# The residual's inverse root in an attention block: made by VectorE in eleven small steps in place of one power on POOL

### What does this kernel compute?

```python
def _layernorm(x, axis=-1, eps=1e-05):
    m = jnp.mean(x, axis=axis, keepdims=True)
    v = jnp.var(x, axis=axis, keepdims=True)
    return (x - m) / jnp.sqrt(v + eps)

h = _L0_tok_ref(x, L0_tok_W, L0_tok_b, 16)        # (8, 512, 128)
h = h + _L0_attn_ref(_layernorm(h), ...)          # inside: x = _layernorm(h); a second norm of x; ... + x
h = h + _L0_ffn_ref(_layernorm(h), ...)           # 64 experts, 6 for a token
```

### Which lines change?

The second `inverse_root` of POOL's stage 1 and its semaphore go. In VectorE's `s1r` the root is made from the same variances: a first guess by a shift and a subtraction on the bits of the number, then three Newton steps of three instructions each. Every one of the eleven instructions waits on a semaphore for its own end before the next is issued.

```diff
+    guess, sq = sb("ln_guess", [P, TJ], I32), sb("ln_square", [P, TJ])
...
         def s1a(b, q):
             need(pool, norm[0], b)
             inverse_root(0, b, var_eps[0], rstd[0], 2 * TJ)
-            need(pool, resid_in, b * 2)
-            inverse_root(0, b, var_eps[0], rstd_r, TJ)
...
+        roots = [0]
+
+        def residual_root(b):
+
+            v, r, g, u = ve[0][:, 0:TJ], rs[0][:, 0:TJ], guess[:, :], sq[:, :]
+
+            def step(ins):
+                roots[0] += 1
+                ins.then_inc(root_step, 1)
+                dve.wait_ge(root_step, roots[0])
+
+            dve.wait_ge(var_eps[0], b + 1)
+            step(nc.vector.tensor_scalar(g, v.bitcast(I32), 1, None, ALU.logical_shift_right))
+            step(nc.vector.tensor_scalar(r.bitcast(I32), g, -1.0, float(0x5F3759DF), ALU.mult, ALU.add))
+            for newton in range(3):
+                step(nc.vector.tensor_tensor(u, r, r, ALU.mult))
+                step(nc.vector.scalar_tensor_tensor(out=u, in0=u, scalar=-0.5, in1=v, op0=ALU.mult, op1=ALU.mult))
+                step(nc.vector.scalar_tensor_tensor(out=r, in0=u, scalar=1.5, in1=r, op0=ALU.add, op1=ALU.mult))
+
         def s1r(b, q):
-            dve.wait_ge(rstd_r, b + 1)
+            residual_root(b)
             need(dve, resid, b)
             shift(0, b).then_inc(resid_in, 1)
             nc.vector.tensor_scalar(rp[0][:, :], rs[0][:, 0:TJ], 1.0, None, ALU.add).then_inc(resid_in, 1)
```

More of the change, by code:

```diff
@@ L666, in attend_and_route @@
     norm = [sem(f"ln{n}_norm") for n in range(3)]
-    rstd_r = sem("ln0_rstd_resid")
+    root_step = sem("ln0_root_step")
     ring_full, ring_used = sem("ring_full"), sem("ring_used")
```

### What did one profiled run look like?

The page is one execution under the profiler, slowest core; times in us unless marked ns, Lnnn a source line. Parts: engine busy times, 40 slices in busy tenths (PEclk is TensorE's granted clock), DMA queues, the critical chain, the costliest instruction groups (busy, mean ns, idle before and its releaser), DMA issues. The chain is left out here.

```text
span 1012.9 us, 17472 instructions
## 1 busy us (share of the span) xinstructions
PE 821.2 (81%) x3870; PEld 555.4 (55%) x3870; DVE 708.1 (70%) x2020; ACT 541.5 (53%) x1170; POOL 690.7 (68%) x734
## 2 busy tenths in 40 slices
PE   6999999999558788889879866238888887788738
PEld 3555555555234454546545534137777776666637
DVE  2999999999798879888898554614444444444448
ACT  3777777777256666766756542013333333333348
POOL 2999999999711127777777777727777777777720
PEclk9999999999769899999999888669999999998969
DMA  5443344333080001111111159124444444444269
GB/s 185 146 144 124 127 149 138 124 128 120 0 182 1 0 9 47 45 44 44 43 45 44 52 201 399 57 66 106 109 110 110 110 108 110 109 110 109 76 258 342
DMA packets 82458, 112.30 MB, mean 111 GB/s; under 512 B 12368, under 2 KB 53712, under 8 KB 81360
## 3 DMA queue, kind: packets, MB, share of 16 engines
q1 hardware_dynamic: 63952, 80.69, 25.3%
q0 software_dynamic: 13312, 28.47, 8.4%
q10 hardware_dynamic: 5120, 2.30, 1.2%
HBM read 76.28 MB, written 35.13 MB: 110 GB/s over the span
## 5 line engine op out<-in xcount | busy, mean ns | idle before, releaser
L1341 POOL DMA_INDIRECT ys<-wide,e_dest x224 | 214.5, 958 | 88.9 <-issue 57.0
L1027 POOL DMA_INDIRECT xs<-scatter_rows,r_slot_int x192 | 197.7, 1030 | 70.0 <-issue 52.7
L208 POOL TENSOR_TENSOR x_weighted<-x_T,x_exp 128x512 f32<-128x512 f32 x128 | 163.1, 1274 | 29.4 <-ACT x_exp L200 29.4
L162 PE MATMUL ps_logit<-x_T,tok_wT_sb 128*128 128x512 f32 x256 | 132.5, 600 | 0.0
L1370 PE MATMUL ps_out<-arena,wide 128*128 x384 | 104.1, 414 | 29.7 <-ACT half_x_hi L1406 20.7
L1414 ACT ACTIVATE wide<-ps_out 128x256 f32<-128x256 f32 x112 | 42.8, 383 | 130.2 <-PE ps_out L1370 104.9
L154 PEld LDWEIGHTS ps_xT<-ident,x_in 128*128 128x128 f32 x512 | 65.0, 143 | 77.0 <-issue 76.0
L180 ACT ACTIVATE x_T<-ps_xT 128x512 f32<-128x512 f32 x128 | 76.4, 597 | 54.4 <-PE ps_xT L154 54.4
L1370 PEld LDWEIGHTS ps_out<-arena,wide 128*128 128x128 f32 x384 | 72.9, 202 | 51.6 <-issue 43.1
L170 PE MATMUL ps_logit<-x_max_bias,x_minus 128*128 128x512 f32 x192 | 98.6, 595 | 0.9 <-ACT x_max_bias L187 0.9
L233 DVE TENSOR_REDUCE x_max<-ps_logit 128x32 f32<-128x512 f32 x128 | 87.5, 684 | 15.1 <-PE ps_logit L162 15.0
(11 more groups left out here) (252 smaller groups left out, 1804.5 us busy)
## 6 DMA issues: line engine op xcount, KB each, us to landing
x_in<-in_x SPq DMA_DIRECT2D x32, 1024.0 KB, 5.3
e_rows<-xs SPq DMA_DIRECT2D x192, 70.0 KB
arena<-ys SPq DMA_DIRECT2D x16, 768.0 KB, 15.1
arena<-in_gu SPq DMA_DIRECT2D x4, 2048.0 KB
xs<-p_zeros SPq DMA_DIRECT2D x4, 1120.0 KB, 13.2
arena<-in_down SPq DMA_DIRECT2D x4, 1024.0 KB
ys<-wide,e_dest POOLq DMA_INDIRECT x224
xs<-scatter_rows,r_slot_int POOLq DMA_INDIRECT x192
```

Source lines behind the costliest of these rows:

```text
L162: nc.tensor.matmul(psL[v % R][:, :], wT[:, :], xT[:, v, :], start=True, stop=True)\
L208: nc.gpsimd.tensor_tensor(xe[:, v % R, :], xT[:, v, :], ex[:, v % R, :], ALU.mult)\
L1027: nc.gpsimd.indirect_dma_start(out=xs, out_offset=bass.IndirectOffsetOnAxis(ap=sli[:, q, k:k + 1], axis=0), in_=rows[:, q, k // K, :], in_ ...
L1341: pool.indirect_dma_start(out=ys, out_offset=bass.IndirectOffsetOnAxis(ap=dest[:, q, n:n + 1], axis=0), in_=yb[:, q, n, :], in_offset=None ...
```

### How fast was the old version?

| What | Value |
|---|---|
| median of 3 runs | 1014.79 us |
| the profiled execution: its time, its span | 1014.75 us, 1012.9 us |
| busy, share of the span: PE, DVE, ACT, POOL | 81%, 70%, 53%, 68% |
| from 400 to 440 us: PE, DVE, ACT, POOL busy | 35.02, 35.16, 26.76, 31.55 us |
| granted TensorE clock from 400 to 440 us | 0.96 |
| L1003, POOL's powers, all 32 | 36.0 us busy, mean 1129 ns |

### What was expected?

VectorE, together with TensorE, was taken to set the attention stage's pace. To 1014.79 us came 17.6 us of steps, less about 2 us swallowed, the power's removal worth nearly nothing: 1030.5 us, 8 times in 10 between 1022 and 1036.

### Did it help?

The edit cost 1.8% of the run time.

The changed kernel takes 1029.62 us (median of 5 runs, 1028.88 to 1031.61) against 1014.79 us before: 14.8 us more, ratio 1.0177 with a 95% interval of [1.0154, 1.02]. The profiled execution took 1028.88 us.

What follows compares the result with a forecast made beforehand.

Steps and rivals of the forecast that it cites:

- That the power's removal is worth nothing: POOL, attention stage: dropping one power of about 1.04 us per batch gains nearly nothing, as nobody waited for the residual's root.
- the way to a faster kernel: VectorE's idle gaps swallow the root, POOL's shorter queue returns most of 4.9 us; near 1010 us; over 0.3% faster: 0.04.
- The price of the steps: VectorE, ahead of the shift: eleven dependent steps at 0.2 us, 2.2 us a batch, 17.6 us in eight batches.
- What VectorE's idle time swallows: VectorE's 4 to 5 idle us a batch, waits for TensorE and ScalarE, swallow a part: about 2 us in all.
- How the delay spreads: ScalarE, which waited 28.4 us for the plus one, takes on the delay and passes it to TensorE; no separate size.
- The sum: Whole kernel: 17.6 us of added steps less about 2 us swallowed, predicted as 1030.5 us.

### Why was the prediction right, and which of its steps missed?

The change moves the residual's root from POOL to VectorE, and the kernel became 14.8 us slower (1029.62 in place of 1014.79 us). The main cause is the time that the eleven dependent steps hold VectorE's in-order queue, 2.16 to 2.31 us in each of eight batches, at a point where VectorE has no idle time before or behind them. With the power taken from POOL and no root made at all, the kernel took 1012.41 us, ratio 0.9991 [0.9971, 1.0012]; so the loss comes with the steps.

- **That the power's removal is worth nothing** held. It was argued from the waits: nobody had waited for the residual's power. The run without any root shows it from one side, and the run with the steps in their place and the power put back on POOL as well from the other: 1031.21 us, ratio 1.0176 [1.0132, 1.0221] against 1.0177 for the change. Nor did POOL's shorter queue give back the 4.9 us that VectorE had waited for the power of the third norm, as the way to a faster kernel supposed: it waited 4.6 us.
- **The price of the steps**, 0.2 us each and 2.2 us a batch, was taken from small instructions of the kernel before that wait for each other and start 0.22 us apart. It measured 0.2 us and 2.16 to 2.31 us, 17.7 us in eight batches for the forecast 17.6. With one Newton step for three, 0.99 to 1.06 us a batch, the kernel took 1022.71 us.
- **What VectorE's idle time swallows** was put at about 2 us in all and came out at 1.9 in the profiled execution: of 17.7 us, 15.8 appear up to the last batch's factor. Its size was not worked out from a row, and the times do not settle it: 14.8 us by the medians would leave 2.9 us swallowed, 18.0 us by the ratio none. By batch the delay is uneven, 0.8 to 3.8 us from one batch to the next, which the flat forecast of some 2 us did not say. Why the idle gaps were no reserve is read from the waits: they are for ScalarE and TensorE, which themselves wait for VectorE, and from 345 to 560 us those for TensorE's hidden products of the experts were 7.0 us before and after. Only a gap that is met at its own place helps. With the steps moved right behind the statistics, into a wait for ScalarE of about 1 us, the kernel took 1022.68 us.
- **How the delay spreads** was only half foreseen. ScalarE waited 47.0 us for its factors in place of 28.4, as argued. That its late residual also holds the PSUM tile of TensorE's next transposes (12.9 us of waits in place of 1.0) was not. No run shows the time to hang on it: with POOL's power put back beside the steps that wait was 8.1 us and the time the same within the intervals, and with the steps run as dead work behind the factors, so that these were on time, it was 2.0 us and the kernel took 1041.93 us. That kernel also lost to TensorE's clock, but TensorE was busy only 10.7 us longer there, from the first batch's factor to the last's, where the stretch became 24.4 us longer than before the change.
- **The sum** makes 1014.79 + 17.6 - 2 = 1030.4 us, stated as 1030.5, for 1029.62 measured. That it is right to 1 us is in part luck: five executions of the kernel before spread over 2.6 us, the attention of the profiled execution began 1.5 us earlier than before the change, and the ratio of 1.0177 would put the changed kernel at 1032.8 us.

The forecast did not ask what part of the 0.2 us is work. With the steps spread between other instructions, each still waiting for the one before, the root cost 0.6 to 1.2 us a batch and the kernel took 1021.3 us.

### What carries over to other kernels?

A chain of small dependent instructions is priced by the spacing of its starts, here 0.2 us a step, not by its busy time or its elements; put long independent instructions between its links, and the same chain cost 0.95 us in place of 2.35 in one batch. Before work is moved off an engine, look who waited for it: POOL's power for the residual had no waiter, so there was nothing to gain, while the receiving engine had no gap at that point of its queue. Idle time of an in-order engine counts as room only at the place where it stands, and only if the work is put there.

### What did the runs show of the hardware?

A wait of a VectorE instruction for the one before it has a price: 128x4 instructions started 0.2 us apart with such a wait and 0.08 us apart without (the shift and the plus one). Behind a product of 128x512 and 0.75 us in the kernel before, an instruction that waits for it started 0.78 us later (421.07 to 421.85 us) and one that does not 0.67 us later (421.85 to 422.52), so the price is much the same, and it weighs where the tiles are small. The Trainium skill, "VectorE: DVE Perf Modes", section "The DRAIN you can't avoid", reports eight copies that took as long with a semaphore behind each as with one behind the last, and its section "Rules for kernel authors" advises to save instructions, not semaphores. On 128x4 tiles these runs differ: the same eleven instructions with the same waits cost 1.0 to 2.2 us a batch less where other work lay between them, and here the measurement decides.

The place of some 2.2 us of VectorE work in a batch went with a different clock of TensorE. With the steps behind the plus one, TensorE waited 4.58 us in one piece, the granted clock fell to 0.50 (1.2 GHz) and stood there for some 10 us, about 8 of them with TensorE at work again, pairs of matmuls took 2.02 in place of 1.14 us, and the kernel took 1041.93 us; with them ahead of the shift, and POOL's power kept in both, the idle time fell into two shorter waits and it took 1031.21 us. From the first batch's factor to the last's TensorE was busy 192.7 us in the one and 184.7 us in the other, so the clock can account for at most about 8.0 of the 10.7 us between these stretches. The Trainium skill, "TensorE: Matmul & The Clock Gate", section "What's actually happening", calls the throttled state the default, which activity releases; this trace agrees, with 0.50 behind the wait and 1.00 again from about 503 us on.
